# One stage of an eight-stage kernel: Laplace attention with three roles for four, statistics behind the scores, and silu in one operation

### Which function is being tuned?

```python
def _L1_attn_a_ref(x, wqk, bqk, gamma, beta, wv, bv, rel_bias):
    qk = silu(x @ wqk + bqk)
    q = qk * gamma[0] + beta[0]
    k = qk * gamma[1] + beta[1]
    v = silu(x @ wv + bv)
    sim = jnp.einsum('bid,bjd->bij', q, k) / S
    sim = sim + rel_pos_bias(S, rel_bias, DIM_QK ** 0.5)[None, :, :]
    # (1 + erf((sim - mu) / (std * sqrt(2)))) / 2
    attn = laplacian_attn_fn(sim)
    attn = jnp.where(causal_mask[None, :, :], 0.0, attn)
    return jnp.einsum('bij,bjd->bid', attn, v)
```

### Which lines change?

`done` is gone as a role: the product with v is added to x at the end of the round of `late`. The scores of a batch signal once, after the fourth block. The four blocks on the diagonal lie side by side in y, g and p, so that one operation makes them and one masks them. Silu replaces Sigmoid with a product on VectorE, for qk and for v. The logarithm and the exponential of ScalarE use one table set, named by hand. `take_statistics` stands behind the y updates of `new`. The rounds are written out and not looped (`rounds_unrolled` calls the body once per round, with the same numbering as `rounds`), and steps of `front` have other turns.

```diff
-STARTS = [sum(S - i * P for i in range(j)) for j in range(TILES + 1)]
-PAIRED = STARTS[TILES]
+STARTS = [S + sum(S - (i + 1) * P for i in range(j)) for j in range(TILES)]
+PAIRED = STARTS[TILES - 1]
+LN_AND_EXP = "natural_log_exp_and_others"
+
+
+def pair_columns(i, j):
+
+    if i == j:
+        return slice(j * P, (j + 1) * P)
+    at = STARTS[j] + (i - j - 1) * P
+    return slice(at, at + P)
 
 
 def laplace_tensor(pe, nc, m, s, f, stage):
-    front = Beside(front_tensor(pe, m, f.ahead, (0, 0, 0), 1))
-
-    def body(new, now, late, done):
+    front = Beside(front_tensor(pe, m, f.ahead, (BATCHES, BATCHES, BATCHES), BATCHES + 1))
+
+    def body(new, now, late):
...
-            if new[1]:
-                pe.wait_ge(f.queries, count(new, 1, 0))
+            if now:
+                pe.wait_ge(f.gates, count(now, 1, 1))
...
-                pe.wait_ge(f.values_biased, count(new, 1, 0))
+            if now:
+                pe.wait_ge(f.values_biased, count(now, 1, 1))
...
             pe.wait_ge(f.queries, count(new, 1, 1))
             pe.wait_ge(f.keys, count(new, 1, 1))
-            if new[1]:
-                pe.wait_ge(f.arguments, count(new, TILES, 0))
+            if now:
+                pe.wait_ge(f.arguments, count(now, TILES, TILES))
             for j in range(TILES):
-                pe.matmul(m.bank[4 + j][:, 0:S - j * P], f.k[:, j * P:(j + 1) * P], f.q[:, j * P:S],
-                          start=True, stop=True).then_inc(f.scores, 1)
+                last = pe.matmul(m.bank[4 + j][:, 0:S - j * P], f.k[:, j * P:(j + 1) * P], f.q[:, j * P:S], start=True, stop=True)
+            last.then_inc(f.scores, 1)
         if late:
-            h = late[1] % 2
             pe.wait_ge(f.values_made, count(late, 1, 1))
             pe.wait_ge(f.added, count(late, 1, 1))
             pe.wait_ge(f.weights, count(late, 2, 2))
             for i in range(TILES):
                 for j in range(i + 1):
-                    at = STARTS[j] + (i - j) * P
-                    last = pe.matmul(m.bank[1][:, i * P:(i + 1) * P], f.p[:, at:at + P],
-                                     f.v[:, h, j * P:(j + 1) * P], start=j == 0, stop=j == i)
+                    last = pe.matmul(m.bank[1][:, i * P:(i + 1) * P], f.p[:, pair_columns(i, j)],
+                                     f.v[:, late[1] % 3, j * P:(j + 1) * P], start=j == 0, stop=j == i)
             last.then_inc(f.out, 1)
...
         if now and not new:
-            pe.wait_ge(f.queries, BATCHES)
+            pe.wait_ge(f.gates, BATCHES)
             pe.wait_ge(f.values_biased, BATCHES)
-            front.until(0)
+            front.until(BATCHES)
         if late and not now:
-            front.until(1)
-
-    rounds(pe, body, 4)
+            front.until(BATCHES + 1)
+
+    rounds_unrolled(body, 3)
 
 
 def laplace_scalar(act, nc, m, s, f, stage):
-    steps = Steps(act, f.scalar_steps, 1)
-    front = Beside(front_scalar(act, m, f.ahead, (0, 0), 1))
-
-    def body(new, now, late, done):
+    front = Beside(front_scalar(act, m, f.ahead, (BATCHES, BATCHES), BATCHES + 1))
+
+    def body(new, now, late):
         if new:
-            h = new[1] % 2
             keep_transposed(act, nc, m, s, new, stage)
             act.wait_ge(f.shared, count(new, 1, 1))
-            if new[1]:
-                act.wait_ge(f.queries, count(new, 1, 0))
-            act.activation(f.sq[:, :], m.bank[2][:, :], ACT.Sigmoid, bias=f.bqk[:, :]).then_inc(f.gates, 1)
+            if now:
+                act.wait_ge(f.queries, count(now, 1, 1))
+                act.wait_ge(f.keys, count(now, 1, 1))
+            act.activation(f.qk[:, :], m.bank[2][:, :], ACT.Silu, bias=f.bqk[:, :]).then_inc(f.gates, 1)
             act.wait_ge(f.values_biased, count(new, 1, 1))
-            if late:
-                act.wait_ge(f.values_made, count(late, 1, 1))
-            act.activation(f.sv[:, h, :], f.vb[:, h, :], ACT.Sigmoid).then_inc(f.value_gates, 1)
+            if new[1] >= 3:
+                act.wait_ge(f.out, count(new, 1, -2))
+            act.activation(f.v[:, new[1] % 3, :], f.vb[:, :], ACT.Silu).then_inc(f.values_made, 1)
         if now:
             n = now[1] % 2
-            if done:
-                act.wait_ge(f.weights, count(done, 2, 2))
             act.wait_ge(f.sizes, count(now, 1, 1))
+            if now[1] >= 2:
+                act.wait_ge(f.weights, count(now, 2, -2))
             act.activation(f.g[:, n, :], f.size[:, n, :], ACT.Gelu)
-            steps.begin(now)
-            steps.done(act.activation(f.inverse[:, n, :], f.size[:, n, :], ACT.Ln))
+            act.activation(f.sign[:, n, :], f.y[:, n, :], ACT.Sign).then_inc(f.signs, 1)
+            act.preload_act_table_set(LN_AND_EXP)
+            act.activation(f.inverse[:, n, :], f.size[:, n, :], ACT.Ln).then_inc(f.logs, 1)
+            act.wait_ge(f.logs, count(now, 1, 1))
             act.activation(f.inverse[:, n, :], f.inverse[:, n, :], ACT.Exp, scale=-1.0).then_inc(f.inverses, 1)
-            act.activation(f.sign[:, n, :], f.y[:, n, :], ACT.Sign).then_inc(f.signs, 1)
         if new:
+            n = new[1] % 2
             act.wait_ge(f.arguments, count(new, TILES, TILES))
-            act.activation(f.size[:, h, :], f.y[:, h, :], ACT.Abs).then_inc(f.absolutes, 1)
+            act.activation(f.size[:, n, :], f.y[:, n, :], ACT.Abs).then_inc(f.absolutes, 1)
         if now and not new:
-            front.until(0)
+            front.until(BATCHES)
         if late and not now:
-            front.until(1)
-
-    rounds(act, body, 4)
+            front.until(BATCHES + 1)
+
+    rounds_unrolled(body, 3)
 
 
 def laplace_vector(dve, nc, m, s, f, stage):
     credit(dve, f.added, 1)
     dve.wait_ge(f.skewed, 16)
-    steps = Steps(dve, f.steps, 1)
     ahead = Steps(dve, f.ahead_steps, 3)
-    front = Beside(front_vector(dve, m, f.ahead, (0, 1, 2, 2, 3)))
-
-    def body(new, now, late, done):
-        if late and not now:
-            front.until(1)
-        if done:
-            dve.wait_ge(f.out, count(done, 1, 1))
-            dve.tensor_tensor(m.x[:, rows(done)], m.bank[1][:, :], m.x[:, rows(done)], ALU.add).then_inc(f.added, 1)
-        if new:
-            if done:
-                dve.wait_ge(f.added, count(done, 1, 2))
-            ahead.begin(new)
-            take_statistics(dve, nc, m, s, after(new, 1), stage, ahead)
-
-
+    front = Beside(front_vector(dve, m, f.ahead, (BATCHES - 1, BATCHES, BATCHES + 1, BATCHES + 1, BATCHES + 1)))
+
+    def body(new, now, late):
         if late:
-            g = f.g[:, late[1] % 2, :]
+            n = late[1] % 2
+            g = f.g[:, n, :]
             dve.wait_ge(f.inverses, count(late, 1, 1))
-            dve.tensor_tensor(g, g, f.inverse[:, late[1] % 2, :], ALU.mult).then_inc(f.phis, 1)
+            dve.tensor_tensor(g, g, f.inverse[:, n, :], ALU.mult).then_inc(f.phis, 1)
         if new:
             dve.wait_ge(f.values, count(new, 1, 1))
-            dve.tensor_tensor(f.vb[:, new[1] % 2, :], m.bank[3][:, :], f.bv[:, :], ALU.add).then_inc(f.values_biased, 1)
+            if now:
+                dve.wait_ge(f.values_made, count(now, 1, 1))
+            dve.tensor_tensor(f.vb[:, :], m.bank[3][:, :], f.bv[:, :], ALU.add).then_inc(f.values_biased, 1)
+            dve.wait_ge(f.gates, count(new, 1, 1))
+            if now:
+                dve.wait_ge(f.scores, count(now, 1, 1))
+            dve.tensor_scalar(f.q[:, :], f.qk[:, :], f.gb[:, 0:1], f.gb[:, 2:3], ALU.mult, ALU.add).then_inc(f.queries, 1)
+            dve.tensor_scalar(f.k[:, :], f.qk[:, :], f.gb[:, 1:2], f.gb[:, 3:4], ALU.mult, ALU.add).then_inc(f.keys, 1)
         if late:
             dve.wait_ge(f.phis, count(late, 1, 1))
             dve.wait_ge(f.signs, count(late, 1, 1))
-            dve.scalar_tensor_tensor(g, g, -0.5, f.sign[:, late[1] % 2, :], ALU.add, ALU.mult).then_inc(f.halves, 1)
+            dve.scalar_tensor_tensor(g, g, -0.5, f.sign[:, n, :], ALU.add, ALU.mult).then_inc(f.halves, 1)
+            dve.wait_ge(f.halves, count(late, 1, 1))
+            dve.scalar_tensor_tensor(by_tile(f.p[:, 0:S]), by_tile(g[:, 0:S]), 0.5, f.causal[:, :].unsqueeze(1).to_broadcast([P, TILES, P]),
+                                     ALU.add, ALU.mult).then_inc(f.weights, 1)
+            dve.tensor_scalar(f.p[:, S:PAIRED], g[:, S:PAIRED], 0.5, None, ALU.add).then_inc(f.weights, 1)
         if new:
-            dve.wait_ge(f.gates, count(new, 1, 1))
-            steps.begin(new)
-            steps.done(dve.scalar_tensor_tensor(f.qk[:, :], m.bank[2][:, :], f.bqk[:, :], f.sq[:, :], ALU.add, ALU.mult))
-            if new[1]:
-                dve.wait_ge(f.scores, count(new, TILES, 0))
-            dve.tensor_scalar(f.q[:, :], f.qk[:, :], f.gb[:, 0:1], f.gb[:, 2:3], ALU.mult, ALU.add).then_inc(f.queries, 1)
-            dve.tensor_scalar(f.k[:, :], f.qk[:, :], f.gb[:, 1:2], f.gb[:, 3:4], ALU.mult, ALU.add).then_inc(f.keys, 1)
-        if now:
-            h = now[1] % 2
-            dve.wait_ge(f.value_gates, count(now, 1, 1))
```

(56 more changed lines are left out.)

### What does the profiler show before the change?

The page is one execution under the profiler, slowest core; times in us unless marked ns, Lnnn a source line. Parts: engine busy times, 40 slices in busy tenths (PEclk is TensorE's granted clock), DMA queues, the critical chain, the costliest instruction groups (busy, mean ns, idle before and its releaser), DMA issues. The chain is left out here.

```text
span 2157.5 us, 28456 instructions
## 1 busy us (share of the span) xinstructions
PE 1647.5 (76%) x8402; PEld 972.8 (45%) x8402; DVE 1663.4 (77%) x3350; ACT 1058.8 (49%) x2010; POOL 1095.8 (51%) x874
## 2 busy tenths in 40 slices
PE   5636957999999995965556975888898798884792
PEld 2315951323333334954345942344344344343691
DVE  6986568888888854556885667999999989998564
ACT  4442660766666783637743633453453453431461
POOL 5634761112222014752227774666666666675776
PEclk8765986999999996977867987898798898896896
DMA  8803233333333301231013620000000000000363
GB/s 249 124 0 54 78 90 51 45 47 46 41 42 42 40 2 44 79 109 26 0 41 95 173 82 6 0 1 1 1 0 0 0 0 0 0 0 19 116 168 103
DMA packets 150618, 108.69 MB, mean 50 GB/s; under 512 B 16744, under 2 KB 141936, under 8 KB 150352
## 3 DMA queue, kind: packets, MB, share of 16 engines
q1 hardware_dynamic: 137296, 80.00, 18.4%
q0 software_dynamic: 13184, 27.06, 4.1%
HBM read 42.97 MB, written 44.38 MB: 40 GB/s over the span
## 5 line engine op out<-in xcount | busy, mean ns | idle before, releaser
L1849 POOL TENSOR_TENSOR m_hc<-m_state,bc 128x512 f32<-128x512 f32 x256 | 377.8, 1476 | 223.4 <-DVE m_state L1783 223.4
L1207 DVE TENSOR_REDUCE maxima<-banks 128x1 f32<-128x512 f32 x512 | 320.5, 682 | 34.5 <-PE banks L1044 33.3
L1706 ACT ACTIVATE banks<-banks,rates 128x512 f32<-128x512 f32 x256 | 168.7, 661 | 340.2 <-PE banks L1544 339.6
L1160 ACT ACTIVATE h_p<-banks 128x512 f32<-128x512 f32 x512 | 274.7, 597 | 114.0 <-PE banks L1052 112.2
L1783 DVE TENSOR_TENSOR_SCAN m_state<-banks,m_drive 128x512 f32<-128x512 f32 x256 | 311.4, 1217 | 24.0 <-ACT banks L1706 21.3
L432 ACT ACTIVATE hid<-banks,slot 128x128 f32<-128x128 f32 x708 | 211.0, 366 | 142.8 <-PE banks L351 142.2
L351 PE MATMUL banks<-xt,slot 128*128 128x128 f32 x1416 | 217.9, 291 | 24.2 <-issue 20.2
L1044 PE MATMUL banks<-ks,qs 128*128 128x512 bf16 x512 | 205.4, 404 | 40.0 <-DMA qs<-nothing 22.7
L621 DVE TENSOR_TENSOR ys<-banks,slot 128x128 f32<-128x128 f32 x262 | 76.4, 292 | 170.7 <-PE banks L359 165.0
L359 PE MATMUL banks<-slot,hid 128*128 128x128 f32 x1416 | 207.7, 283 | 0.0
L351 PEld LDWEIGHTS banks<-xt,slot 128*128 128x128 f32 x1416 | 190.5, 203 | 32.3 <-issue 28.0
(11 more groups left out here) (629 smaller groups left out, 3217.6 us busy)
## 6 DMA issues: line engine op xcount, KB each, us to landing
xg<-sorted_x SPq DMA_DIRECT2D x38, 256.0 KB
sorted_y<-ys SPq DMA_DIRECT2D x38, 256.0 KB
qs<-part SPq DMA_DIRECT2D x144, 64.0 KB
ks<-part SPq DMA_DIRECT2D x144, 64.0 KB
sorted_x<-zeros SPq DMA_DIRECT2D x3, 1984.0 KB, 15.6
xg<-rows SPq DMA_DIRECT2D x20, 258.0 KB
t1w<-in_t1w SPq DMA_DIRECT2D x16, 256.0 KB, 5.8
yg<-home SPq DMA_DIRECT2D x16, 256.0 KB
```

Of the source, the lines that this page charges most:

```text
L1160: act.activation(f.p[:, slot % 2, j, :], m.bank[5 + item % SHIFTED_BANKS][:, :], ACT.Exp, scale=1.0 / math.sqrt(HD)).then_inc(f.exps, 1)
L1207: dve.reduce_max(f.maxima[:, tile, head:head + 1], m.bank[bank][:, :], AX_X).then_inc(f.ring_read, 1)
L1706: act.activation(m.bank[2 + n % 2][:, :], m.bank[2 + n % 2][:, :], ACT.Exp, scale=f.rates[:, col:col + 1]).then_inc(f.decays, 1)
L1849: pool.tensor_tensor(f.hc[:, n % 8, :], f.state[:, n % 4, :], f.bc[:, now[1] % 2, 1, :], ALU.mult).then_inc(f.weighed, 1)
```

### What were the times without the change?

| | |
|---|---|
| time, median of three runs | 2154.91 us |
| profiled execution, its span | 2157.5 us |
| Laplace stage in it, about | 965 to 1118 us |
| in 1022 to 1038 us: PE, VectorE, ScalarE, GpSimd busy | 9.07, 13.08, 12.91, 5.42 us |
| the same stretch, granted TensorE clock, share of full | 0.79 |
| VectorE, q and k (L1466, L1467), mean of one | 566 and 902 ns |
| VectorE, qk and v products (L1463, L1471), mean of one | 744 and 680 ns |
| VectorE, adding the half (L1474), 1,280 columns | 818 ns |
| VectorE, mask (L1478), four per batch | 286 ns each |
| ScalarE, each pass over 1,280 columns (L1413 to L1420) | 1.25 to 1.27 us |

### Faster or slower?

The edit cost 0.79% of the run time.

| | before | after |
|---|---|---|
| time, median | 2156.18 us (2153.94 to 2157.74, 4 runs) | 2173.53 us (2171.79 to 2176.55, 4 runs) |
| ratio after to before, 95% interval | | 1.0079 [1.0063, 1.0094] |
| profiled execution, its span | 2157.5 us | 2172.6 us |
| start of y of batch 0 to start of y of batch 7 | 110.7 us | 125.5 us |
| the same for one batch | 15.8 us | 17.9 us |

The kernel is 17.4 us slower. The profiled executions differ by 15.1 us, of which the seven passes from y to y are 14.8 us and the end of the stage 4.9 us; the first y starts 2.95 us earlier, 2.55 of it because the last addition of the stage before ends earlier in this execution. That leaves 1.6 us by which the stages behind this one are shorter in this execution.

What follows compares the result with a forecast made beforehand. The prediction took a loop over all engines, closed by the late statistics, to set the pace: terms sum to 19.0 to 19.5 us a batch against 15.9, 22 us more in seven periods, giving 2176 us, range 2161 to 2191.

Steps and rivals of the forecast that it cites:

- The loop through all engines: From one batch's y through statistics, GpSimd, transposes and scores to the next y: 19.0 to 19.5 us a pass, against 15.9.
- 22 us more in seven passes: Over the stage's eight batches: seven periods, each some 3.2 us longer, make 22 us.
- The end of the stage: Where VectorE's routing work for the next stage leads: within 1 or 2 us, the last-but-one batch's product no longer hidden.
- y and statistics: Loop terms on VectorE: y 2.0 us, four updates of 0.49, then the next batch's statistics 1.85 us.
- GpSimd up to the transposes: Loop term for normalising the next batch after its statistics: 5.6 us, perhaps 5.0 with less beside it.
- transposes up to the end of silu: Loop term from the transposes to the end of the first gate: 4.6 us.
- q up to the scores: Loop term for making q and k: about 1.2 us with the handover.
- scores up to y: Loop term for the scores, now waited for whole: 3.9 us.
- TensorE's clock: If TensorE, waiting longer, is granted a lower clock, a pass takes 20.5 us.
- The saved work: About 1.9 us a batch off VectorE and a 1.28 us table load off ScalarE become idle time.
- a pace without the loop: Were nothing else touched, ScalarE's 11.6 us of work and about 2 us of waits would set 13.8 us a batch.
- The saved table load: On ScalarE, one table load of 1.28 us is removed per batch.

### Why was the prediction right, and where its terms were off?

The main cause of the slowdown is the place of the statistics. In the changed kernel VectorE takes the mean and variance of the next batch behind the y updates of the current one, GpSimd can normalise only then, and TensorE's transposes, which open the next round, wait for GpSimd: seven waits, 39.1 us. Putting the statistics back at the start of the round, with everything else changed, brought the time from 0.8% above the kernel before to 0.4% below it (2151.3 against 2159.3 us; by its ratio the changed kernel would take 2176.3 us on that chip). Moving the statistics alone in the old kernel made it 1.3% slower (2187.3 us). So the late statistics cost 28 us without the rest of the change and 25 us with it, and the rest is a gain either way.

- **The loop through all engines was forecast, and it set the pace.** Forecast 19.0 to 19.5 us for a pass, between 17.4 and 20.5; measured 16.5 to 20.1, 17.9 on average, against 15.8 before; three passes of 16.5 to 16.8 lie below the lower bound. The forecast of 22 us more in seven passes was too high by 7: it was 14.8. The end of the stage was forecast too low by 3 to 4 us, so the two misses offset in part, and the total (21 us forecast, 17.4 measured) came out closer than its parts: that much was luck.
- **What missed was the size of the sum's terms, in both directions.** One pass of 20.14 us, with the forecast term in brackets: y and statistics 3.43 (3.85); GpSimd up to the transposes 4.85 (5.0 to 5.6); transposes up to the end of silu 4.61 (4.6); the wait for the value sum on VectorE 1.62 (not in the sum); q up to the scores 1.10 (1.2); scores up to y 4.53 (3.9). A pass of 16.51 us differs in two terms: GpSimd 3.25, scores 2.50. That the term up to silu came out at 4.6 is luck too: in the kernel before, the table load of the gate stood behind the projection, 1.28 us in the open; now it runs beside the projection, but transposes and projection run at the lower clock and take 1.12 and 2.07 us for 0.60 and 1.12.
- **The missing term was the value sum.** VectorE adds the bias of v before it makes q and k, so q waits for the second projection too, which takes 1.92 us at the lower clock and took 1.05 with the statistics put back. With q and k made ahead of the value sum, all else as changed, the kernel took 2159.5 us, level with the kernel before and 17 us below the changed one.
- **GpSimd was mis-sized.** The forecast took 5.6 us, from the end of the statistics to the end of GpSimd's work, from a place where VectorE worked beside it, and lowered it to 5.0. Where VectorE waits for ScalarE's absolute values instead, it is 3.25 us: the last multiplication takes 1.04 us. It takes 2.10 us where VectorE has begun to multiply g by the inverses just before it, as in three of the seven passes.
- **TensorE's clock was the other spread, and was named.** The forecast had 20.5 us for a pass if TensorE, waiting longer, was granted a lower clock: the pass of 20.1 us had a granted clock of 0.66. But it went up again in others, 0.81 and 0.79 in the last two, and y followed 2.5 us after the start of their scores. The forecast had no average of the two. With the statistics put back, the clock was 0.74 to 0.88, the transposes took 0.60 for 1.12 us in six of seven passes, and the projection 1.13 for 2.07 in the pass looked at, so for these two the low clock followed from the wait. For the scores that is not shown: they were 2.4 to 4.6 us of work in the changed kernel's passes, and still 3.90 us in a pass with the statistics put back.
- **The end of the stage was forecast at 1 to 2 us more and cost 4.9.** The rows are below. The mechanism was named, its size was not: VectorE stands 4.79 us before the addition, for the product of the last batch but one. Before, VectorE took the routing statistics while that product ran (1094.76 and 1094.99 us). Now it takes them at 1102.15, ahead of the weights that the product needs, so the product starts only at 1112.30, when they can hide nothing. And the normalising of eight tiles, 2.1 us, now comes behind the addition, where it had stood ahead of it. From the limiting of the sizes to this addition it was 14.4 us and is 16.3; from it to the copy of the logits 5.3 and 7.5; the rest of the stage's end adds 0.9. With the statistics put back the first two of these stretches were still 15.6 and 7.4 us, so they do not hang on the place of the statistics. Neither the missing role nor the new turns of the routing steps were tried by themselves.
- **The saved work was forecast to become idle time, and not all of it did.** With the statistics late in both, the old kernel took 2187.3 us and the changed one 2176.3, so the rest of the change saved 11 us though the loop was closed. One pass of each shows work that is gone from the loop: y and the statistics take 3.43 us for 4.52, and q starts 6.23 us after the transposes for 8.41, since VectorE no longer multiplies g by the sign (1.48 us) and no longer makes the qk product (0.74 us) ahead of q. Waiting for all four blocks of scores lost 2.4 us of this. With the statistics early in both, the rest saved 8 us. There the seven passes took 99.7 us, 11.0 less than before, and the end of the stage 37.6 for 35.4 us. For a pace without the loop the forecast had 13.8 us a batch, and this kernel has 14.2; that ScalarE sets it was not shown. Which of silu, masks, roles or written-out rounds gives how much was not tried.
- **The saved table load is real.** The eight loads of 1.28 us ahead of the exponential are gone, but from an engine that was not the limit. The Trainium skill, "ScalarE: Activation LUTs", What ACT_TABLE_LOAD costs, says that a switch of sets costs a drain of about 1380 ns besides the load of 1283 ns. Here the load agrees and the drain does not show: in the changed kernel the operation before a load ends at 1055.63, the load starts at 1055.65 and Gelu at 1056.94, 1.29 us later, so the measurement decides.

The end of the stage in the kernel before, from the timeline (start, busy us, engine, line, operation, count, idle before): routing statistics, the product of the last batch but one, its addition.

```profile
1094.76 1.64 DVE L472 BATCH_NORM_STATS2 front2bn<-x 128x6 f32<-128x128 f32 x8
1094.99 4.61 PE L1379 MATMUL banks<-lap_v,lap_p 128*128 128x128 f32 x20 [7.00 <-DVE lap_p L1478]
...
1102.58 0.69 DVE L1441 TENSOR_TENSOR x<-banks,x 128x512 f32<-128x512 f32 x1
```

The same after the change; the first row is GpSimd's multiplication in a pass where VectorE waits.

```profile
1083.81 1.04 POOL L181 TENSOR_TENSOR xn<-xn,rstd 128x512 f32<-128x512 f32 x1
...
1102.15 1.65 DVE L472 BATCH_NORM_STATS2 front2bn<-x 128x6 f32<-128x128 f32 x8
...
1112.30 4.61 PE L1386 MATMUL banks<-lap_v,lap_p 128*128 128x128 f32 x20 [14.96 <-DVE lap_p L1466]
1116.94 0.69 DVE L1488 TENSOR_TENSOR x<-banks,x 128x512 f32<-128x512 f32 x1 [4.79 <-PE banks L1386]
1117.67 2.14 DVE L488 TENSOR_SCALAR front2xn<-x,front2mean,front2rstd 128x128 f32<-128x128 f32 x8
```

### What carries over to other kernels?

When an operation is moved into another engine's waiting time, follow its result and not its cost: 1.8 us of statistics fitted the gap behind y, but their consumer's consumer opens the next round. Write down the loop from an operation back to itself and sum it before moving a part of it; here, with that loop closed, the rest of the change gave 11 us, and in the pass looked at these came from work that lay on the loop, not from the idle time beside it. Work done a batch ahead should be issued as early in the round as its inputs allow.

### What did the runs show of the hardware?

- A piece of 1.6 us cut from the loop (q and k ahead of the value sum) made a pass 2.6 us shorter on average. TensorE, idle for 4.1 to 6.2 us before the transposes, ran them in 1.11 and 1.12 us and the projection in 2.07 us, the lower of its two clocks. In the kernel with the statistics put back, where the transposes follow the product with v directly, they took 0.60 and 1.13 us.
- GpSimd's multiplication of 128x512 took 1.04 us alone. Where it began 0.41 us behind a VectorE product of two operands in SBUF, it took 2.10 us. Where GpSimd began first, it kept its 1.04 us and VectorE paid: 1.36 us for 0.83 in limiting the sizes, which has one such operand, and, with the statistics put back, 2.33 us for 1.48 in multiplying g by the sign, which has two. In these rows the one that began second paid. The Trainium skill, "GPSIMD Engine Reference", Key points, says that GpSimd shares its interfaces to SBUF with VectorE, with contention for VectorE instructions that have two SBUF inputs or run in a two-port mode. The rows with two such inputs agree with it; that the limiting ran in such a mode is not shown.
- Writing the rounds out in place of a loop, which was not tried alone, cost less than the other parts saved: with the statistics put back, such a kernel is faster than the looped one before.
